# Eight ScalarE sums over the weights' low bits moved from steps 14-52 to steps 42-79, and the flag from step 60 to 84

**Trace summary.** How to read it: one execution, slowest core, us unless ns; L and a number is a source line. 1 busy time by engine, 2 the same in 40 slices (tenths; PEclk the granted TensorE clock), 3 DMA queues, 4 the chain that set the end, 5 groups by cost and what they waited for, 6 DMA issues and landing times.

```text
span 170.2 us, 2919 instructions; the slowest of 8 cores (168.5 to 170.2 us)
## 1 busy us (share of the span) xinstructions
PE 148.4 (87%) x932; PEld 103.6 (61%) x932; DVE 126.3 (74%) x471; ACT 112.7 (66%) x220; POOL 71.2 (42%) x109
## 2 busy tenths in 40 slices
PE   3869978799889999998899987999999999999910
PEld 3739855585535676574574454465488767787900
DVE  4568699989688799795867979549659539468881
ACT  3931465568997989877667566676455497874800
POOL 8348707759711413222125781617662480302020
PEclk9999999969999999999999999999999999999995
DMA  4699202150330422411020000000000000000102
GB/s 122 123 281 336 85 0 62 31 202 6 97 134 2 146 89 62 169 35 31 0 53 12 4 0 0 0 4 0 0 0 0 0 4 0 0 2 0 62 4 65
DMA packets 4384, 9.46 MB, mean 56 GB/s; under 512 B 912, under 2 KB 2320, under 8 KB 4368
## 3 DMA queue, kind: packets, MB, share of 16 engines
q1 hardware_dynamic: 3792, 8.66, 16.5%
q10 hardware_dynamic: 576, 0.59, 1.3%
HBM read 4.01 MB, written 0.52 MB: 27 GB/s over the span
## 4 chain that ended last, share of the span: by engine, by line
PE 49%; DVE 18%; ACT 17%; issue 8%; POOL 4%; ACTq 1%; POOLq 1%; DVEq 0%
PE banks L616 9%; PE banks L581 8%; PE banks L597 7%; DVE banks L1115 7%; PE banks L648 7%; PE banks L649 6%; PE banks L501 4%; PE banks L495 3%; ACT probs L820 3%; PE banks L523 2%; ACT alone_all L946 2%; DVE work L1172 2%; DVE work L1169 1%; ACT v_sb L944 1%; DVE qrows_all L1177 1%
## 5 line engine op out<-in xcount | busy, mean ns | idle before, releaser
L1115 DVE CUSTOM_DVE_ANT_0 banks<-banks,later 128x128 f32<-128x128 f32 (+3 forms) x128 | 59.4, 518 | 9.4 <-PE banks L581 9.1
L820 ACT ACTIVATE probs<-banks 128x512 f32<-128x512 f32 (+1 forms) x88 | 45.8, 564 | 7.1 <-PE banks L597 6.8
L581 PE MATMUL banks<-alone_all,qT_all 128*128 128x512 f32 (+1 forms) x88 | 39.2, 450 | 3.5 <-DVE rowmax L1115 3.1
L449 POOL TENSOR_SCALAR_AFFINE_SELECT probs<-probs 128x512 f32<-128x512 f32 x32 | 20.3, 636 | 43.6 <-ACT probs L820 43.5
L597 PE MATMUL banks<-qT_exp,alone_all 128*128 128x128 f32 (+3 forms) x128 | 35.2, 335 | 1.2 <-issue 0.7
L581 PEld LDWEIGHTS banks<-alone_all,qT_all 128*128 128x128 f32 x88 | 16.9, 193 | 20.8 <-DVE rowmax L1115 14.1
L597 PEld LDWEIGHTS banks<-qT_exp,alone_all 128*128 128x128 f32 x128 | 23.1, 197 | 5.4 <-ACT probs L820 3.1
L616 PE MATMUL banks<-probs,v_sb 128*32 128x128 f32 (+3 forms) x256 | 22.2, 441 | 0.9 <-POOL probs L449 0.5
L383 POOL TENSOR_TENSOR rstd<-veps,neg_half 128x4 f32<-128x4 f32 x8 | 8.5, 1060 | 27.2 <-DVE veps L1037 27.2
L1115 DVE DVE_READ_ACCUMULATOR2_ANT rowmax<- 128x1 f32 x128 | 18.1, 141 | 0.0
L649 PE MATMUL banks<-alone_all,w_hi 128*128 128x512 f32 (+1 forms) x48 | 16.4, 356 | 0.0
(11 more groups left out here) (126 smaller groups left out, 255.6 us busy)
## 6 DMA issues: line engine op xcount, KB each, us to landing
ffn_f<-ffn_w SPq DMA_DIRECT2D x4, 704.0 KB, 10.0
w_hi<-ffn_f SPq DMA_DIRECT2D x4, 704.0 KB, 3.5
alone_all<-kT_flat SPq DMA_DIRECT2D x28, 64.0 KB, 2.0
out<-x_sb SPq DMA_DIRECT2D x4, 128.0 KB, 1.9
x_sb<-x SPq DMA_DIRECT2D x1, 256.0 KB, 4.6
wqkv<-qkv_w ACTq DMA_DIRECT2D x1, 192.0 KB, 3.2
qkvb<-qkv_b ACTq DMA_DIRECT2D x1, 192.0 KB, 4.4
x_sb<-x ACTq DMA_DIRECT2D x1, 128.0 KB, 2.8
```

The lines of the kernel that those rows point to most:

```text
L449: nc.gpsimd.affine_select(out=diag, in_=diag, compare_op=ALU.is_ge, fill=0.0, base=0, pattern=[[0, PER], [1, P]], channel_multiplier=-1).t ...
L581: nc.tensor.matmul(banks[:, BANK_S + n % SRING, 0:len(heads) * nk], qT_max[:, u % 2, qt * P:nk], kT[:, u % KRING, heads[0]:heads[-1] + 1, ...
L820: nc.scalar.activation(probs[:, kt, heads[0]:heads[-1] + 1, 0:nq], banks[:, BANK_E + n % ERING, 0:len(heads) * nq].rearrange("p (h n) -> p ...
L1115: last = nc.vector.tensor_tensor_reduce(score, score, later[:, (TILES - 1 - qt) * P:], 1.0, MASKED, ALU.add, ALU.max, rowmax[:, b, qt, hea ...
```

**Starting point.**

- time, median of 3: 171.8 us (171.35 to 172.22)
- profiled execution, span of the slowest core: 170.2 us
- spans of all cores: 168.5 to 170.2 us
- busy: PE, DVE, ACT, POOL: 148.4, 126.3, 112.7, 71.2 us
- granted TensorE clock, by core: 0.980 to 0.990

**Computes.**

```python
# x: (16, 512, 128); 16 heads of 8
def attn(x):                       # rope, causal softmax
    qkv = x @ qkv_w.T + qkv_b      # -> q, k, v; q and k turned by rope
    s = where(causal, -inf, q @ k.T * HD ** -0.5)
    return (softmax(s) @ v) @ proj_w.T + proj_b
def ffn(x):                        # 128 -> 512 -> 512 -> 512 -> 128, weights in {-1, 0, 1} with a scale for each output
    h = silu(x @ w1.T * s1) * (x @ w2.T * s2)
    h = gelu(h @ h1.T * s_h1)
    h = gelu(h @ h2.T * s_h2)
    return h @ w3.T * s3
x = x + layernorm(attn(layernorm(x)))
x = x + layernorm(ffn(layernorm(x)))
```

**Patch.** The steps at which ScalarE makes its eight sums are moved, and the step at which TensorE adds them over the partitions (VectorE reads the result two steps later). Nothing else differs: the instructions are the same ones in another order.

```diff
-FLAG_STEP = 60
+FLAG_STEP = 84
 
 HIGH_AFTER = (2, 3, 4, 5)
-LOW_SUMS = (14, 19, 25, 30, 36, 41, 47, 52)
+LOW_SUMS = (42, 47, 53, 58, 63, 69, 74, 79)
```

**Estimate beforehand.** The bound differs by stretch: ScalarE is fullest from 36 to 52 us, TensorE from 62 to 72 us. Gains of 1.6 (early sums) and 0.7 (flag) less 0.3 (late sums) give 2.0 us, so 169.8 us, range 168.5 to 171.2.

**After the run.** New time over old: 0.9832, so faster.

The changed kernel takes 168.95 us (168.86 to 169.02, 4 runs) against 171.57 us for the one before beside it: the ratio is 0.9832 with a 95% interval of 0.9809 to 0.9855. That is faster by 1.7%, or about 2.9 us by the ratio (2.5 to 3.3 us by its interval); the two medians lie 2.6 us apart. The prediction was 169.8 us, from a gain of 2.0 us. The profiled span went from 170.2 to 167.1 us.

A forecast was written before the change was run, and what follows sets the result against it.

The forecast's parts named there:

- ScalarE bounds the early stretch: 36 to 52 us: ScalarE is fullest, busy 14.63 of 16 us; moving three sums sheds about 2.3 us, gain taken as 1.6.
- The cap: 36 to 52 us: TensorE's 14.11 us of work becomes the floor and limits the gain from the early sums to 1.9 us.
- The flag: Step 62: q6's transposes waited 1.1 us for VectorE's reading of the flag; moving it to step 84 gains 0.7 us.
- The discount: Flag's old place: part of the 1.1 us wait would have gone to the score reductions anyway, so only 0.7 us taken.
- The late places: 76 to 106 us: four more sums add 3.1 us to ScalarE, which has room; charged 0.3 us.
- a sum costs nothing where TensorE looks full: 62 to 72 us, two sums: TensorE busy all 10.00 us, ScalarE 8.70, so a sum there costs nothing.
- The other side: Four late sums each cost 0.77 us as TensorE waits for exponentials: 3.1 against 2.3 us gained, 172.6 us; slower by over 0.5%: 0.05.

**Why the prediction was right, and where its terms were off.**

**Main cause.** The sums and the flag were taken out of two places where other engines stood behind them, and put where little does: 1.7 us were gained at the old places of the early sums, 1.2 us at the old place of the flag, 0.2 us at the sums of steps 36 to 52, and 0.3 us were lost at the flag's new place. ScalarE's copies of the transposed q, k and m (m is q with its row maxima; q2 belongs to unit 2, a batch and four heads) and the first tanh serve as landmarks here, on cores with an undisturbed clock. The first tanh of the feed-forward part begins at 108.56 us in place of 111.50, 2.9 us earlier, as much as the ratio of 0.9832 gives. The parts add up from one kernel to the next: moving the flag alone gained 1.0 us (111.50 to 110.49), moving the sums of steps 36 to 52 as well 0.3 (to 110.22), those of 14 and 19 0.4 (to 109.86), those of 25 and 30 1.3 (to 108.56). Each figure is one core's trace of one execution; the other undisturbed cores of the same executions lie within 0.15 us of it. The device times, with intervals of about 0.4 us to each side, agree with the sum but do not resolve the small parts.

**ScalarE bounds the early stretch: right, and the size met partly by luck.** The prediction took 1.6 us for the three sums between 36 and 52 us, a choice below a cap and not a sum of prices, and 1.7 us are gained by the time m2 is copied. With the sums of steps 25 and 30 put back there (and those of 14 and 19 at 47 and 53) the first tanh came 1.3 us later than in the changed kernel; with all four early sums kept it came 1.7 us later. The sum at step 25 pays its whole 0.8 us (q3 goes from 0.4 to 1.2 us ahead), because ScalarE had no idle time around it: it had an exponential and two copies of high parts in every step, and VectorE waited for those high parts. The one at step 30 pays 0.5 and the one at step 19 0.4 us. The one at step 14 pays nothing: q2, after it, starts at 35.99 us before and 35.98 after, and in its place ScalarE waits 0.94 us in place of 0.16 for TensorE's scores. Where only part was paid, ScalarE is handed the rest as idle time: behind step 19 its copy of k3 now waits 0.35 us for TensorE's transposes, and began without idle time before.

**The cap was not reached.** The prediction held that TensorE's work of 14.11 us in this stretch would be the floor and cap the gain at 1.9 us. The same work, from the copy of q2 to that of m2 on undisturbed cores, took 17.40 us before, with ScalarE busy 15.80, TensorE 15.50 and VectorE 14.89 us of it. After the change it takes 15.69 us, with 13.64, 15.00 and 14.90 us busy. ScalarE is no longer the fullest, but TensorE is not full either, with 0.7 us idle. The one engine that its weight loads are shown to wait for between 41.0 and 53.4 us is VectorE, for row maxima, 2.3 us in place of 3.9. TensorE's work was a bound and not what set the gain; that was how much of each sum the next wait took up.

**The flag: the mechanism right, the size too small.** The prediction took 0.7 us, out of a wait of 1.1 us of the transposes of q6 for VectorE's reading of the flag, which used the same bank. Moving the flag alone gained 1.2 us between the copies of m4 and q6. The discount was wrong, since it supposed that the row maxima would take back part of the wait. They stand behind the same stop: TensorE, held by q6, was late with the next scores, and VectorE stood idle 1.87 us ahead of them, 1.03 us after the change and 0.98 us with the flag alone moved. The whole wait was paid, plus part of the two flag instructions of VectorE. That the meeting with q6 is the cause is shown by the flag moved two steps forward, to 58 and not to 84: 0.6 us came back at q6 as well, and the kernel's ratio was 0.9956.

**The late places: charged with 0.3 us, and not for what costs there.** The prediction charged this for four sums moved behind step 60; they cost nothing. With four of them moved from 36-52 to 63-79, nothing was lost, and 0.3 us were won at the places they left, where two weight loads had waited 0.22 us each for exponentials, behind the sums of steps 41 and 52. So the claim that a sum costs nothing where TensorE looks full, from which the prediction put these places at nothing, was too strong: from m2 to m4 TensorE is shown busy for all of 19.05 us in the kernel before, and the same work takes 18.81 us after. What does cost late is the flag. Its two instructions stand ahead of the last row maxima and delay them by 0.26 us, so that 0.2 us were lost between m6 and m7 even without a late sum, and 0.3 us in the changed kernel. The charge of 0.3 us thus has the right size by luck. The error, 2.0 against 2.9 us, is 0.5 us of the flag's hold on q6, 0.2 to 0.3 us at the sums of steps 36 to 52, which the prediction put at nothing, and 0.1 us of the early sums.

**The other side.** The way to a slower kernel, each late sum holding up an exponential that TensorE needs, did not happen. With four sums at 63 to 79 one weight load waited for an exponential between 54 and 104 us, 0.41 us near the end, and the same wait stands in the kernel with no late sum. In the changed kernel it is the only one too, 0.41 us at 100.55 us.

**What to carry to other kernels.**

An instruction without a deadline belongs where its engine waits for others on both sides, and the worth of moving it is read from its neighbours: full price where the engine has no idle time around it, part of it where the next wait takes it up, nothing where the engine would wait that long anyway. One step may decide it: sums at steps 41 and 52 each held up a weight load for 0.22 us, sums at 42 and 53 none. A tiny step that uses a shared buffer costs what its neighbours in the buffer's order wait, so count how far the user ahead and the user behind are: here a flag two steps earlier gave back half of the loss (0.6 of 1.2 us), and then waited 0.6 us for the user ahead. When an engine that feeds another is stopped, do not discount the wait by the other's work; look whether that one goes idle too.

**What the runs showed of the hardware.**

Single cores fall to a lower granted clock near the start of the scores, in every kernel here. Busy time by stretch in the kernel before, first core 2, then core 0:

```profile
30.00:33.00 3.00, 2.18 (x12) 1.23 (x11) 2.93 (x17) 1.68 (x5) 2.84 (x6) 1.00 0.00 0
33.00:36.00 3.00, 2.87 (x12) 2.82 (x13) 2.96 (x14) 2.19 (x6) 1.06 (x2) 0.59 0.52 148
36.00:39.00 3.00, 3.00 (x15) 2.21 (x13) 2.40 (x8) 2.32 (x5) 2.41 (x5) 0.84 0.46 183
```

```profile
30.00:33.00 3.00, 2.18 (x12) 1.24 (x11) 2.93 (x17) 1.67 (x5) 2.84 (x6) 1.00 0.00 0
33.00:36.00 3.00, 2.86 (x18) 2.62 (x19) 3.00 (x15) 2.57 (x7) 1.28 (x3) 1.00 0.52 148
```

Both cores had TensorE busy 2.18 of the 3 us ahead, and one then ran most of the next 3 us at 1.2 GHz (0.59 of 2.4 GHz on average). It copied q2 at 37.12 us against 35.99 and was still 1.1 us late at m7 (105.66 against 104.56). The Trainium skill, "TensorE: Matmul & The Clock Gate", Part 1, "What's actually happening", says that "the default state is throttled, and activity releases the throttle". The fall after a stretch with gaps and the return once TensorE was busy (0.84 from 36 to 39 us, full clock from 39 us) agree with that, but nothing in these rows tells which core falls. The slowest core was such a core in five of the six profiled executions. Two of the eight cores fell in the profiled runs of the kernel before and of the changed one, and between two and five in those of the others. A difference of 0.3 us between kernels is therefore read from cores that did not fall, and not from the slowest ones.
